# A new order of work on three engines in the second feed-forward block of a decoder

### What does this kernel compute?

```python
def fp4_quant_dequant(x):
    xb = x.reshape(shape[:-1] + (shape[-1] // 16, 16))
    scale = jnp.maximum(jnp.max(jnp.abs(xb), axis=-1, keepdims=True) / 6.0, 1e-12)
    idx = jnp.searchsorted(_MID, jnp.abs(xb / scale))
    return (_GRID[idx] * jnp.sign(xb / scale) * scale).reshape(shape)

def fp4_linear(x, w):
    return jnp.einsum('bsk,nk->bsn', fp4_quant_dequant(x), fp4_quant_dequant(w))

x = _layernorm(x + warped_context)           # (4, 1024, 256)
h = silu(fp4_linear(x, w_gate)) * fp4_linear(x, w_up)     # 704 wide
x = _layernorm(x + fp4_linear(h, w_down))
```

### Which lines change?

In PE's step the turn of x, for tile n+1 in place of n+2, and the down projection, for tile n-3 in place of n-2, go first; gate and up go last. In ACT's step the copy of turned x (now tile n+1) and of turned h go first, then both Relus, and the Silus go behind the first norm's scaling. In DVE's step the product of gate and up follows the first residual sum, and the second residual sum, its statistics and their aggregate move down, each between pieces of the quantising.

```diff
@@ PE
 def step(n):
     if exists(n + 1):
-        gate_up(n + 1)
+        turn_x(n + 1)
+    if exists(n - 3):
+        down(n - 3)
     if exists(n - 2):
         turn_h(n - 2)
     if exists(n + 4):
         expand(n + 4)
-    if exists(n + 2):
-        turn_x(n + 2)
-    if exists(n - 2):
-        down(n - 2)
+    if exists(n + 1):
+        gate_up(n + 1)
@@ ACT
 def step(n):
     if exists(n + 1):
-        keep_gate(n + 1)
+        keep_x(n + 1)
+    if exists(n - 2):
+        keep_h(n - 2)
     if exists(n + 2):
         act.wait_ge(x_exp, n + 3)
         rise(xr[:]).then_inc(x_step, 1)
     if exists(n - 1):
         act.wait_ge(h_exp, n)
         rise(hr[:]).then_inc(h_step, 1)
-    if exists(n - 2):
-        keep_h(n - 2)
     if exists(n + 3):
         first.finish_scaled(act, n + 3, ...)
-    if exists(n + 2):
-        keep_x(n + 2)
+    if exists(n + 1):
+        keep_gate(n + 1)
@@ DVE
-    if exists(n):
-        multiply(n)
     if has_x:
         reduce_x(n + 2)
     if has_first:
...
         first.add(dve, n + 3, v, ps[:, E, 0:D], apart=True)
     if exists(n):
+        multiply(n)
+    if has_first:
+        first.stats(dve, n + 3, v)
+    if exists(n):
         reduce_h(n)
     if has_first:
-        first.stats(dve, n + 3, v)
+        first.aggregate(dve, n + 3, v)
+
+    if has_x or exists(n):
+        scales(n)
     if has_final:
         dve.wait_ge(y_done, n - 2)
...
         final.add(dve, n - 3, w, ps[:, Y, 0:D], apart=True)
-    if has_first:
-        first.aggregate(dve, n + 3, v)
-    if has_final:
-        final.stats(dve, n - 3, w)
-
-    if has_x or exists(n):
-        scales(n)
-    if has_final:
-        final.aggregate(dve, n - 3, w)
     if has_x:
...
         dve.tensor_tensor(split(xn[:]), blocks(n + 2), ...).then_inc(x_unit, 1)
+    if has_final:
+        final.stats(dve, n - 3, w)
+    if has_x:
...
         add_step(xn[:], xr[:], xn[:]).then_inc(x_sum, 1)
+    if has_final:
+        final.aggregate(dve, n - 3, w)
+    if has_x:
         dve.wait_ge(x_sum, n + 3)
         take_step(xn[:], xr[:]).then_inc(x_round, 1)
```

### What did one profiled run look like?

One profiled execution on the slowest core, in us unless ns is written; L12 is line 12 of the kernel. 1 busy time (PEld: TensorE's weight loads), 2 busy tenths in 40 slices (PEclk: granted clock), 3 DMA queues, 4 the chain that ended last, 5 costly groups with the idle time before them and its releaser, 6 DMA issues. The chain is left out here.

```text
span 2519.9 us, 30790 instructions
## 1 busy us (share of the span) xinstructions
PE 1879.2 (75%) x8952; PEld 1082.2 (43%) x8952; DVE 1685.1 (67%) x3893; ACT 1066.1 (42%) x2993; POOL 617.5 (25%) x957
## 2 busy tenths in 40 slices
PE   4698998989959599999498677868864010299997
PEld 2243443444326366666243233754431000166665
DVE  1676867767713377777537968757864388688885
ACT  1265665656743355555136622101114242244443
POOL 3222132131110011111003400532331000055554
PEclk8799999999989799999699988989987555599999
DMA  5303223032022300000100000010001000100000
GB/s 138 90 29 92 43 60 88 7 91 63 2 72 65 97 1 0 0 0 1 38 0 0 0 0 0 0 52 26 1 5 29 17 1 1 31 9 15 13 16 17
DMA packets 55191, 76.15 MB, mean 30 GB/s; under 512 B 19600, under 2 KB 44545, under 8 KB 51457
## 3 DMA queue, kind: packets, MB, share of 16 engines
q1 hardware_dynamic: 52761, 74.24, 10.8%
q10 hardware_dynamic: 2304, 0.40, 0.1%
HBM read 48.22 MB, written 26.01 MB: 29 GB/s over the span
## 5 line engine op out<-in xcount | busy, mean ns | idle before, releaser
L513 DVE TENSOR_REDUCE nm<-banks 128x1 f32<-128x512 f32 (+3 forms) x608 | 369.9, 657 | 178.0 <-PE banks L706 152.1
L453 ACT ACTIVATE PT<-banks 128x512 f32<-128x512 f32 (+3 forms) x768 | 345.3, 493 | 238.4 <-PE banks L719 229.8
L1464 PE MATMUL banks<-XT,wguT 128*128 x576 | 257.5, 607 | 59.5 <-ACTq L1608 25.4
L702 PE MATMUL banks<-Ks,Qs 96*128 96x512 bf16 (+3 forms) x768 | 237.5, 340 | 64.3 <-DMA Ks<-parts_d 52.5
L719 PE MATMUL banks<-Qs,Ks 99*128 99x512 bf16 (+3 forms) x768 | 251.4, 334 | 15.8 <-ACT PT L453 10.4
L1464 PEld LDWEIGHTS banks<-XT,wguT 128*128 128x128 f32 x576 | 111.0, 195 | 205.5 <-issue 189.8
L1136 ACT ACTIVATE Pr<-banks,nmx 128x77 f32<-128x77 f32 x512 | 158.7, 329 | 90.4 <-DVE nmx L1010 87.6
L387 POOL TENSOR_SCALAR_AFFINE_SELECT PT<-PT 128x512 f32<-128x512 f32 x128 | 81.2, 635 | 420.6 <-ACT PT L453 420.6
L734 PE MATMUL banks<-PT,V 128*32 128x512 f32 (+3 forms) x1536 | 164.3, 500 | 0.0
L2394 PE MATMUL banks<-wguT,h_xqT 128*128 128x352 f32 x512 | 161.6, 469 | 1.9 <-ACT h_xqT L2478 1.9
L1185 PE MATMUL banks<-G,xnT 128*128 (+2 forms) x384 | 151.8, 519 | 0.9 <-ACT xnT L1145 0.9
(11 more groups left out here) (347 smaller groups left out, 3790.2 us busy)
## 6 DMA issues: line engine op xcount, KB each, us to landing
parts_d<-part SPq DMA_DIRECT2D x96, 128.0 KB
Qs<-parts_d SPq DMA_DIRECT2D x16, 384.0 KB
Ks<-parts_d SPq DMA_DIRECT2D x16, 384.0 KB
vw_d<-vws SPq DMA_DIRECT2D x32, 154.0 KB
VW<-vw_d SPq DMA_DIRECT2D x4, 1152.0 KB
X<-in_x_dram SPq DMA_DIRECT2D x4, 1024.0 KB
Qs<-parts_d SPq DMA_DIRECT2D x16, 256.0 KB
Ks<-parts_d SPq DMA_DIRECT2D x16, 256.0 KB
```

The source lines that it names most:

```text
L453: act.activation(PT[:, K % 3, h, 0:n], scores_at(G, k, h)[:, 0:n], ACT.Exp, scale=HD0 ** -0.5).then_inc(exp_done, 1)
L513: dve.tensor_reduce(out, a, AX.X, ALU.max, negate=True).then_inc(s_maxed, 1)
L702: mm = pe.matmul(o[:, a * stride:a * stride + k1 - k0], Qs[0:ROWS, G % NG, h, t * P:(t + 1) * P], Ks[0:ROWS, G % NG, h, k0:k1], start=True ...
L1464: mm = pe.matmul(ps[:, m, :], env.wguT[:, c, k, m * P:(m + 1) * P], env.XT[:, c, bass.ds(BLK * b, BLK)], start=c == 0, stop=c == CH - 1)
```

### How fast was the old version?

| | |
|---|---|
| median of 3 runs (lowest to highest) | 2520.74 us (2520.03 to 2522.94) |
| profiled execution, its own time | 2521.63 us |
| span of its profile | 2519.9 us |
| PE busy, whole span | 1879.2 us, 75% |
| DVE busy | 1685.1 us, 67% |
| ACT busy | 1066.1 us, 42% |
| POOL busy | 617.5 us, 25% |
| chain that ended last, PE rows of gate and up (L2394) | 6% of the span |
| the same, down projection (L2446) | 4% |
| the same, turn of h into its own bank (L2416) | 1% |

### Did it help?

The edit saved 0.96% of the run time.

The changed kernel took 2496.05 us (median of 4 runs, 2494.86 to 2499.26) where the kernel before took 2520.39 us: a ratio of 0.9904, interval 0.9886 to 0.9921, or 24.3 us less.

The account below looks back on a forecast made before the run. PE was taken as the bound, busy 47.26 of 50 us. Steady tiles saving 15 us and the drain 4, with the fill little changed, took 2521 less 19 to 2502 us, range 2494 to 2513.

Parts of the forecast that it names:

- The main cause: Steady tiles: PE's idle time is nearly one wait, the turn of x waiting until ACT has copied h out.
- The steady term: 27 steady tiles: each saves PE's 0.57 us wait for the copy of h, 15.5 us, counted as 15.
- new small gaps: Steady tiles: a little of the 15.5 us saving held back for them, so 15 is counted.
- The loop: Steady tiles: turn of h round to next turn of h takes 7.8 us, about 8 with hand-overs, below PE's 9.1.
- The strongest case against the forecast: Steady tiles: the loop outgrows the old period, 10.0 us a tile, time 2530 us; chance of slower 0.08.
- The drain: End of the block: copies of h go ahead of a Relu; 4 us of 5.6 us of waits come back.
- Should change little: Fill at the block's start: little change expected, no size given.

### Why was the prediction right, and which terms were off?

The forecast was 2502 us, 19 less than before, with a range of 2494 to 2513; measured were 2496.05 us, 24.3 less. The cause was right; that the sum came so near is in part luck, since the steady tiles gave 7.2 us more than the forecast, the drain 1.0 more, and the fill took 3.5 back.

**The main cause.** TensorE (PE) was the bound, and once in every tile it had to wait until ScalarE had copied the turned hidden values h out of PSUM. In the new order gate and up, 4.7 us of work, stand between the turn of h and all that needs its copy. The chain that ended last held 1.09 us of copies and hand-overs a tile before and none after; PE was busy 47.26 of 50 us before and 50.00 after, at a granted clock of 1.00 in both; the pitch, from one tile's gate and up to the next, fell from 9.66 to 8.88 us. Of the 23.6 us by which the block shrank 22.2 lie in these steady tiles. That the PSUM bank shared by turned x and the last two pieces of turned h was the cost is ruled out: with these two pieces moved to another bank and the old order, the pitch was 9.42 us, because the down projection met the rest of the wait.

**The steady term: right in its cause, short in its size.** The forecast was 0.57 us of idle time a tile, 15.5 us over 27 tiles, taken as 15; measured were 22.2. Idle time in PE's rows was read as the price of the wait. These rows show one tile of the kernel before and one after (start, duration, line, idle time):

```profile
2362.51 0.49 PE L2436 MATMUL banks<-ctx,path 77*128 77x256 bf16 x3
2363.55 0.41 PE L2407 MATMUL banks<-ident,h_xq 128*128 128x128 f32 x2 [0.55 <-ACT h_hqT L2488]
```

```profile
2346.98 0.49 PE L2436 MATMUL banks<-ctx,path 77*128 77x256 bf16 x3
2347.31 4.90 PE L2394 MATMUL banks<-wguT,h_xqT 128*128 128x352 f32 x16
```

Before, 1.04 us lay between the start of expand (L2436) and that of the turn of x; after, 0.33 from expand to the next work, without a wait: a price of 0.71 where 0.55 was shown. The tail of the expand counts as busy and would have been covered by the work behind it. With 0.08 us more from other rows of the stream this makes some 0.79 us of pitch, 21.2 us over 27 tiles. The other 1.0 us comes from the last three of these tiles, which have no expand. In the old order expand lay within the wait, so their pitch stayed 9.66; in the new one it falls to 8.55. Putting the turn of x back behind the turn of h, with a second wait behind it, agreed with this price: 1.02 us of idle time shown, 1.47 us more of pitch, 2545.69 us. The steady term also held something back for new small gaps; there were none.

**The loop.** It was said that turn of h, copy, Relu of x, rounding and GpSimd's two passes close a loop of 7.8 us, under PE's own 9.1. It held: in one tile after, the turn of h starts at 2346.27 us and GpSimd's second pass for the next ends at 2354.13, 7.86 us later; the next turn of h starts at 2355.14, when PE is free. The loop is that short only with ScalarE's Relus ahead of its Silus. With PE's new order and ScalarE's old one the pitch was 10.26 us and the kernel took 2537.16 us, slower than before; with ScalarE's new order and PE's old one 13.65 us and 2629.93; with both, and VectorE's old one, 8.89 us and 2500.42. The strongest case against the forecast was a loop past the old period, 10.0 us a tile, because VectorE would reach the Relus late. With all three orders it did not come. Each of the two orders alone does make a loop past the old period, but by another way: PE's through the Silus that stand ahead of the Relu of x, ScalarE's through the copy of h that stands ahead of it.

**The drain.** The forecast was 4 us, from copies of h that go ahead of a Relu of h on ScalarE; measured were 5.0. The step itself held: the two waits for a copy, 2.98 and 2.62 us, became 0.79 each, 4.0 us less, and ScalarE's order alone is enough for it: with that order alone they were 0.58 and 0.79, with PE's alone 2.03 and 2.62, with VectorE's alone 2.31 and 1.37. That the total came near is luck, for the forecast lacked four terms that come to only some 1 us together. A turn of h now waits 2.44 us for GpSimd. One more wait of 0.79 is gone, because the last gate and up now stand between that down projection and its turn of h. Of two down projections that ran slow, 4.69 and 4.57 us, one is left (4.62) where others take 3.05: 1.6 us of clock. And some 0.8 us is one turn of h that the new order does ahead of the last gate and up. With ScalarE's order alone waits of 2.44 and 1.29 us for GpSimd took the place of the copies', and the drain was only 0.5 us shorter; with VectorE's alone it was 4.1 shorter, 3.2 of it because no down projection ran slow.

**The fill.** "Should change little" was wrong by 3.5 us. The new order has one gate and up less between a tile's own and its turn of h, so the first turn of h waits 3.24 us for GpSimd with nothing put ahead of it, and gate and up behind it run at a lower clock, 5.80 us in place of 4.90. With gate and up of tile 3 ahead of that turn, and the Relus ahead of its copy, the fill was back to 42.2 us from 45.6; the time, 2493.18 us, could not be told from that of the changed kernel.

VectorE's new order had no term of its own in the forecast. Alone it changed nothing measurable in the time (ratio 0.9993, 0.9981 to 1.0005). On top of the other two orders the block was 3.3 us shorter in one profile each, of which 1.3 are a clock that stayed low for longer behind the same wait; the times, 2500.42 and 2496.05 us, do not tell them apart.

### What carries over to other kernels?

On the engine that sets the pace, put the longest piece of other work between producing a value and needing its copy; moving only the waiting instruction, or its bank, lets the next one meet the same wait. Reorder in-order engines together: draw the loop through all of them, for two orders that win together may each lose alone. Price a wait by start-to-start times with and without it, not by the idle time shown, and look at fill and drain by themselves, since a deeper or shallower pipeline moves time between them.

### What did the runs show of the hardware?

A wait of PE of 2 us and more in these stages is often paid twice, the second time in clock. These are windows of the kernel after: behind the wait of 3.24 us in the fill, and behind the one of 2.44 us in the drain:

```profile
2211.00:2214.00 3.00, 2.54 (x11) 2.05 (x12) 2.49 (x9) 1.55 (x5) 1.76 (x5) 0.61 0.00 0
```

```profile
2478.00:2483.00 5.00, 4.87 (x15) 3.56 (x16) 2.00 (x3) 1.33 (x3) 1.63 (x3) 0.67 0.07 26
```

The granted clock falls to 0.61 and 0.67 of full speed as a mean over the stretch, and later stands at 1.00 again. The down projection took 4.62 us in the second of them and 3.05 right after, so that this stretch cost 1.6 us on top of the wait. The length of the wait alone does not decide it. The same wait of 2.31 us in the drain was followed by a down projection of 3.05 us at a granted clock of 1.00 with VectorE's order alone (first row), and by one of 4.74 us at 0.63 with PE's and VectorE's (second row):

```profile
2495.24 3.05 PE L2446 MATMUL banks<-wdT,h_hqT 128*128 128x256 f32 x12 [2.31 <-ACT h_hqT L2488]
```

```profile
2528.05 4.74 PE L2446 MATMUL banks<-wdT,h_hqT 128*128 128x256 f32 x12 [2.31 <-ACT h_hqT L2488]
```

A wait of 2.03 us, with PE's order alone, was followed by 4.69 us, and in the kernel with the turn of x put back behind the turn of h a gate and up of 6.69 us stood behind waits of 0.55 and 0.47 only. Nor is the price fixed: behind the same wait of 2.44 us it was 6.21 us from the turn of h to the next in the kernel after, and 7.38 in one with the same order there. Differences of a microsecond between two profiles of fill or drain can therefore be the clock's. The Trainium skill, page "TensorE: Matmul & The Clock Gate", part "The HAM clock gate", states that the clock has two levels, 1.2 and 2.4 GHz, and that the lower one is the default, which activity lifts. The trace agrees in that the granted clock is 0.50, the lower level, over 2180 to 2190 us, where PE came from 109.88 us of idle time, and 1.00 in the steady tiles, so the values between are read here as a mixture of both.
